# Two cross-attention layers: the second layer's image-prompt probabilities transposed on VectorE and placed by DMA

## The edit

In layer 1 a unit's ip probabilities are no longer transposed on TensorE and copied by ScalarE. VectorE transposes them in 32x32 blocks into `pipT`, and four DMAs of SyncE place them into four rows of `pT`, shared by all heads (so the rows of the value tile shrink from 16 to 4). The value product moves to the start of the slot after. The four heads of a unit share one product buffer, so that one reduction makes their four norms; the Newton iteration becomes one power operation on GpSimd, and the addition of both ip scores moves from VectorE to GpSimd. Layer 1's first two output chunks finish together a slot later, and their stores and loads move with them.

```diff
-    PV_LAG = (6, 7)
+    PV_LAG = (6, 8)
+        def ip_unit(*a):
+            return of(*a, lag=7, count=G, stride=2, layers=(1,))
+        def place_ip(sp, m, par, g, layer):
+            sp.wait_ge(pipT_done, G * (m - B) + g + 1)
+            rows = pT[(par * G + g) % 2][WIN:WIN_IP].rearrange("p h (t q r) -> p (h t) q r", t=NT, r=BLK)
+            for q in range(P // BLK):
+                sp.dma_start(rows[:, :, q, :], pipT[q * BLK:q * BLK + N_IP]).then_inc(ip_in, 16)
...
-        def refine_norm(pool, m, par, g, layer):
...
+        def ip_logits(pool, m, par, g, layer):
...
+            nc.gpsimd.tensor_tensor(rnorm[:], norm2[:], neg_half[:], ALU.pow).then_inc(rnorm_done, 1)
...
+            nc.gpsimd.tensor_tensor(dot[:], dot[:], rnorm[:].unsqueeze(2).to_broadcast([P, HT, N_IP]), ALU.mult).then_inc(sem_done, 1)
...
+            nc.gpsimd.tensor_tensor(logit[:], att[:, g].rearrange("p h t n -> p (h t) n"), dot[:], ALU.add).then_inc(logit_done, 1)
...
                     if isinstance(n, int) and n == B and slot > G:
                         load_w1(sp, 1, slot - G - 1)
+                    if ip := ip_unit(n, par, cur, prev, slot):
+                        place_ip(sp, *ip)
                     if slot >= 6 and has_prev:
                         store_out(sp, n - 1, 1 - par, slot - 6, prev)
...
-                    if ipu:
-                        act.wait_ge(it_ready, G * (ipu[0] - B) + ipu[2] + 1)
-                        nc.scalar.activation(pT[(ipu[1] * G + ipu[2]) % 2][WIN:WIN_IP],
-                                             o_ps[WIN:WIN_IP, :].unsqueeze(1).to_broadcast([HG * N_IP, HG, S]),
-                                             ACT.Copy).then_inc(it_copied, 1)
...
+            def context_norm(m, mp, g, layer):
...
+                nc.vector.tensor_reduce(norm2[:], prod[:, :, 0:L_TEXT], AX.X, ALU.add).then_inc(norm_done, 1)
+                dve.wait_ge(norm_done, 2 * q + 1)
+                nc.vector.tensor_scalar(norm2[:], norm2[:], EPS * EPS, None, ALU.max).then_inc(norm_done, 1)
...
             def ip_back(m, mp, g, layer):
...
+                nc.vector.tensor_tensor(pip[:, 0:HT * N_IP].rearrange("p (a n) -> p a n", n=N_IP), logit[:],
+                                        ip_den[:].unsqueeze(2).to_broadcast([P, HT, N_IP]), ALU.mult).then_inc(pip_done, 1)
+                dve.wait_ge(pip_done, q + 1)
...
+                nc.vector.transpose(pipT[:], pip_blocks).then_inc(pipT_done, 1)
...
                     if su:
                         softmax_front(*su)
-                    if not ipu and (u := pv_unit(*a)):
+                    if u := pv_unit(*a):
                         split_o_lo(*u)
+                    if u := ip_unit(*a):
+                        ip_back(*u)
                     if su:
                         key_sums(*su)
+                        key_sums_inverse(*su)
...
-            def transpose_ip(m, mp, g, layer):
-                pe.wait_ge(pip_done, 2 * (G * (m - B) + g) + 2)
-                pe.wait_ge(o_lo, G * m + g)
-                for t in range(NT):
-                    mm = nc.tensor.transpose(o_ps[0:WIN_IP, t * P:(t + 1) * P], pip[:, t, :], ident[:])
-                mm.then_inc(it_ready, 1)
...
             def values_product(m, mp, g, layer):
                 pe.wait_ge(t_copied, 10 * m + 2 * g + 2)
...
-                    pe.wait_ge(it_copied, G * (m - B) + g + 1)
+                    pe.wait_ge(ip_in, 16 * (P // BLK) * (G * (m - B) + g + 1))
```

More of the change, by code:

```diff
@@ L47 @@
 WIN = 96
-WIN_IP = WIN + HG * N_IP
+WIN_IP = WIN + N_IP
+BLK = 32
 E_PAD = WIN - L + 1
@@ L537, in attention_block @@
         gm = sb("gm", [P, WIN])
[L538 to L549, removed]
+        HT = HG * NT
+        prod = sb("prod", [P, HT, L])
+        norm2 = sb("norm2", [P, HT])
+        rnorm = sb("rnorm", [P, HT])
+        neg_half = sb("neg_half", [P, HT])
+        att = sb("att", [P, G, HG, NT, N_IP])
+        dot = sb("dot", [P, HT, N_IP])
+        logit = sb("logit", [P, HT, N_IP])
+        ip_max = sb("ip_max", [P, HT])
+        ip_den = sb("ip_den", [P, HT])
+        pip = sb("pip", [P, HT * N_IP + BLK - N_IP])
+        pipT = sb("pipT", [P, HT, BLK])
         e = sb("e", [P, G, E_ROW])
@@ L629, in norm_unit, with outputs_of @@
             return of(*a, lag=6, count=G, stride=2, layers=(1,))
+        def ip_unit(*a):
+            return of(*a, lag=7, count=G, stride=2, layers=(1,))
+        def outputs_of(slot, prev, has_cur):
+            if not has_cur:
+                return range(KC) if slot == G + 1 else ()
+            if prev == 0:
+                return [slot - G] if slot >= G else []
+            return {6: [0, 1], 7: [2], 8: [3], 9: [4]}.get(slot, [])
         def first(m, i=0):
@@ L701, in load_values @@
             if layer == 1:
[L702 to L706, removed]
+                sp.dma_start(val[WIN:WIN_IP, :], values_ip.rearrange("(b n) c -> b n c", n=N_IP)[b]).then_inc(valip_in, 16)
+        def place_ip(sp, m, par, g, layer):
[3 more added lines that the diff above has]
+                sp.dma_start(rows[:, :, q, :], pipT[q * BLK:q * BLK + N_IP]).then_inc(ip_in, 16)
         def values_count(m, layer):
@@ L729, in normalise @@
             nc.gpsimd.tensor_tensor(v, v, r.unsqueeze(3).to_broadcast([P, 2, HG, keys_of(layer)]), ALU.mult).then_inc(prob_done, 1)
-        def refine_norm(pool, m, par, g, layer):
[L733 to L755, removed]
+        def ip_logits(pool, m, par, g, layer):
+            q = G * (m - B) + g
+            pool.wait_ge(norm_done, 2 * q + 2)
+            if not first(m - B, g):
+                pool.wait_ge(sem_done, q)
+            nc.gpsimd.tensor_tensor(rnorm[:], norm2[:], neg_half[:], ALU.pow).then_inc(rnorm_done, 1)
+            pool.wait_ge(rnorm_done, q + 1)
+            pool.wait_ge(dot_done, q + 1)
+            nc.gpsimd.tensor_tensor(dot[:], dot[:], rnorm[:].unsqueeze(2).to_broadcast([P, HT, N_IP]), ALU.mult).then_inc(sem_done, 1)
+            pool.wait_ge(sem_done, q + 1)
+            pool.wait_ge(att_done, 10 * (m - B) + 2 * g + 2)
+            if not first(m - B, g):
+                pool.wait_ge(pipT_done, q)
+            nc.gpsimd.tensor_tensor(logit[:], att[:, g].rearrange("p h t n -> p (h t) n"), dot[:], ALU.add).then_inc(logit_done, 1)
         block = ctx.enter_context(nc.Block())
@@ L778, in half @@
                         sp.dma_start(tail_res[c], xs[prev][n - 1 - B * prev, c]).then_inc(tail_in, 16)
+                    for slot in range(SLOTS):
+                        if ip := ip_unit(n, par, cur, prev, slot):
+                            place_ip(sp, *ip)
                     for c in range(KC):
@@ L799, in half @@
                         load_keys(sp, n + 1, g, nxt)
-                    if slot == 5 and has_prev and has_cur:
+                    if slot == 5 + (prev or 0) and has_prev and has_cur:
                         sp.wait_ge(pv_ready, G * n)
@@ L809, in half @@
                         load_w1(sp, 1, slot - G - 1)
+                    if ip := ip_unit(n, par, cur, prev, slot):
+                        place_ip(sp, *ip)
                     if slot >= 6 and has_prev:
                         store_out(sp, n - 1, 1 - par, slot - 6, prev)
-                    if slot >= 5 and slot < 8 and has_prev:
-                        load_res(sp, n - 1, 1 - par, slot - 3, prev)
+                    if has_prev and 5 + prev <= slot < 8 + prev:
+                        load_res(sp, n - 1, 1 - par, slot - 3 - prev, prev)
                 if isinstance(n, int) and n == B:
@@ L903, in half, with copy_dot @@
                         split_x_hi(n + 1, slot - G, 1 - par)
[L904 to L916, removed]
+            def copy_dot(m, mp, g, layer):
+                q = G * (m - B) + g
+                act.wait_ge(prod_done, HG * q + HG)
+                if not first(m - B, g):
+                    act.wait_ge(logit_done, q)
+                nc.scalar.activation(dot[:], prod[:, :, L_TEXT:L], ACT.Copy).then_inc(dot_done, 1)
             def evac_o(m, mp, g, layer):
@@ L959, in key_sums_inverse, with context_product @@
                 nc.vector.reciprocal(den[:, 1, :], den[:, 0, :]).then_inc(rden_done, 1)
-            def context_norm(m, mp, i, layer, hh):
+            def context_product(m, mp, i, layer, hh):
                 g, hp = divmod(i, 2)
                 h = 2 * hp + hh
[L965 to L984, removed]
-                nc.vector.tensor_scalar(norm2[two][:], norm2[two][:], EPS * EPS, 0.5, ALU.max, ALU.mult).then_inc(seed_step, 1)
-                if not (isinstance(r, int) and G * r + g < 2):
-                    dve.wait_ge(dotn_done, G * r + g - 1)
-                dve.wait_ge(seed_step, c + 1)
-                nc.vector.tensor_scalar(y[two][:].bitcast(I32), norm2[two][:].bitcast(I32), 1, None,
-                                        ALU.arith_shift_right).then_inc(seed_step, 1)
-                dve.wait_ge(seed_step, c + 2)
```

(140 more changed lines are left out.)

142 lines of the change are left out of this document (37 added, 105 removed).

## The program it belongs to

```python
# layer 1 (the second)
scores_t = einsum('bhsd,bhtd->bhst', q, k_t) * attn_scale
probs_t = softmax(scores_t)                                   # 77 text keys
text_out = einsum('bhst,bhtd->bhsd', probs_t, v_t)
attn_scores = einsum('bhsd,bhnd->bhsn', q, k_ip) * attn_scale # 4 ip keys
qsem = _l2norm(einsum('bhst,bte->bhse', probs_t, text_ehs))
sem = einsum('bhse,bne->bhsn', qsem, _l2norm(ip_ehs))
probs_ip = softmax(attn_scores + SEM_SCALE * sem) * spatial_mask[None, None, :, None]
out = (text_out + einsum('bhsn,bhnd->bhsd', probs_ip, v_ip)) @ W_out + b_out + residual
```

## Baseline

| what | value |
| --- | --- |
| median of 3 runs (lowest, highest) | 1364.56 us (1356.24, 1368.15) |
| span of the profiled execution | 1369.3 us |
| mean granted TensorE clock | 0.986 |
| busy over the whole span: PE, DVE, ACT, POOL | 93%, 66%, 43%, 32% |
| busy in 1000 to 1100 us (layer 1): PE, DVE, ACT, POOL | 92.25, 77.31, 45.91, 38.64 us |
| units of layer 1 in 800 to 1340 us | 31 |
| mean of the four operations that end the ip softmax (L1018, L1020, L1022, L1028) | 208, 253, 175, 225 ns |

### Profiler output for the unedited kernel

The page is one execution under the profiler, slowest core; times in us unless marked ns, Lnnn a source line. Parts: engine busy times, 40 slices in busy tenths (PEclk is TensorE's granted clock), DMA queues, the critical chain, the costliest instruction groups (busy, mean ns, idle before and its releaser), DMA issues.

```text
span 1369.3 us, 24499 instructions
## 1 busy us (share of the span) xinstructions
PE 1279.6 (93%) x7925; PEld 1057.2 (77%) x7925; DVE 909.3 (66%) x1853; ACT 590.3 (43%) x980; POOL 443.9 (32%) x912
## 2 busy tenths in 40 slices
PE   7989988999999999999999899898998989989987
PEld 7988986777777777777877777687776877777764
DVE  3425337666666666665787787777877778778773
ACT  3324315444444444444444444444444444444442
POOL 1211004333232333323343443434434334343331
PEclk9999999999999999999999999999999999999999
DMA  8978932132231322235161211212212022120121
GB/s 252 146 275 201 274 105 59 44 107 67 85 90 51 107 64 87 90 90 165 43 182 28 79 39 41 77 37 51 66 32 87 22 66 67 25 85 19 46 70 39
DMA packets 108701, 121.80 MB, mean 89 GB/s; under 512 B 54123, under 2 KB 72539, under 8 KB 108319
## 3 DMA queue, kind: packets, MB, share of 16 engines
q1 hardware_dynamic: 103807, 98.24, 26.4%
q0 software_dynamic: 4768, 22.02, 5.0%
HBM read 82.95 MB, written 37.26 MB: 88 GB/s over the span
## 4 chain that ended last, share of the span: by engine, by line
PE 40%; issue 22%; POOL 16%; DVE 5%; ACT 1%; POOLq 1%; DVEq 0%; ACTq 0%
PE a_proj_ps L1185 23%; PE a_s_ps L1099 6%; PE a_t_ps L1119 5%; POOL a_e L729 4%; PE a_o_ps L1162 4%; POOL x_hl L721 3%; POOL a_yx L744 2%; POOL a_dot L753 2%; POOL a_y L748 2%; POOL a_yx L742 2%; POOL a_yx L746 2%; PE a_g_ps L1135 1%; DVE a_fused L1004 1%; PE a_o_ps L1144 1%; DVE a_prod L976 1%
## 5 line engine op out<-in xcount | busy, mean ns | idle before, releaser
L729 POOL TENSOR_TENSOR a_e<-a_e,a_den 128x616 f32<-128x616 f32 (+1 forms) x160 | 191.5, 1197 | 613.0 <-DVE a_den L959 613.0
L1185 PE MATMUL a_proj_ps<-x_hl,wq_hl 128*128 128x512 f32 x1200 | 310.0, 400 | 3.2 <-PEq L118 3.2
L1185 PE MATMUL a_proj_ps<-a_o_hl,wo_hl 128*128 128x512 f32 x1155 | 303.6, 402 | 4.1 <-DVE a_o_hl L932 4.1
L1185 PEld LDWEIGHTS a_proj_ps<-x_hl,wq_hl 128*128 128x128 f32 x1200 | 218.4, 190 | 53.4 <-issue 15.2
L1185 PEld LDWEIGHTS a_proj_ps<-a_o_hl,wo_hl 128*128 128x128 f32 x1155 | 208.6, 190 | 55.0 <-issue 13.4
L876 ACT ACTIVATE a_pT<-a_t_ps 96x1024 f32<-96x1024 f32 x160 | 162.8, 1018 | 103.1 <-PE a_t_ps L1119 103.0
L950 DVE TENSOR_REDUCE a_den<-a_e 128x8 f32<-128x616 f32 (+1 forms) x160 | 124.5, 778 | 116.3 <-ACT a_e L894 116.3
L1135 PEld LDWEIGHTS a_g_ps<-a_gm,a_pT 96*128 96x128 f32 x1280 | 167.8, 193 | 25.0 <-DVE a_prod L976 9.6
L942 DVE TENSOR_REDUCE a_row_max<-a_s_ps 128x8 f32<-128x616 f32 (+1 forms) x160 | 124.6, 779 | 86.9 <-PE a_s_ps L1099 86.9
L1099 PE MATMUL a_s_ps<-a_key_bd,a_q_hl 128*128 128x308 f32 x960 | 176.8, 320 | 4.0 <-DVE a_q_hl L1058 3.4
L1119 PEld LDWEIGHTS a_t_ps<-a_ident,a_e 128*96 128x96 f32 x1280 | 141.9, 129 | 48.3 <-issue 36.8
(11 more groups left out here) (100 smaller groups left out, 1232.7 us busy)
## 6 DMA issues: line engine op xcount, KB each, us to landing
a_res<-xT SPq DMA_DIRECT2D x40, 256.0 KB, 3.2
x1T<-a_outs SPq DMA_DIRECT2D x40, 256.0 KB, 3.2
a_xraw<-x1T SPq DMA_DIRECT2D x40, 256.0 KB, 2.8
a_xraw<-xT SPq DMA_DIRECT2D x35, 256.0 KB, 2.8
a_res<-x1T SPq DMA_DIRECT2D x35, 256.0 KB, 2.9
outT<-a_outs SPq DMA_DIRECT2D x35, 256.0 KB, 3.1
keys<-kst SPq DMA_DIRECT2D x40, 154.0 KB, 9.9
a_key_bd<-keys SPq DMA_DIRECT2D x320, 19.2 KB, 2.2
```

The costliest lines, as they stand in the source:

```text
L729: nc.gpsimd.tensor_tensor(v, v, r.unsqueeze(3).to_broadcast([P, 2, HG, keys_of(layer)]), ALU.mult).then_inc(prob_done, 1)
L1185: mm = nc.tensor.matmul(bank, w[:, a, k, c * P:(c + 1) * P], rhs[:, b, k, :], start=(k == 0 and a == b == 0), stop=(k == k_of - 1 and a == 1))
```

## A guess before measuring

The prediction took TensorE to bound layer 1 and summed minus 67, plus 38, 68 and 23, minus 10 to about 50 us slower: 1415 us, between 1360 and 1460, with chances faster 0.2, same 0.1, slower 0.7.

## On the chip

New time over old: 1.107, so slower.

The change makes the kernel slower: 1505.23 us median (1502.37 to 1511.01, 4 runs) against 1361.45 us for the kernel before (4 runs, one more than in the table ahead of the prediction), a ratio of 1.107 (95% interval 1.103 to 1.110). The profiled execution took 1509.2 us, with a mean granted TensorE clock of 0.925 where it was 0.986.

The account below looks back on a forecast made before the run.

Parts of the forecast that it names:

- Bound by TensorE in layer 1, waits decide: Layer 1: TensorE sets the pace, busy 92 of 100 us; VectorE, ScalarE and GpSimd are relieved but not the limit.
- The wait of an ordinary unit: Value product opening TensorE's slot: last placed row lands 1.6 us after it could start, 38 us over some 24 units.
- The units held back by the x load: Slots 5 and 7: placement stands behind the next x load, TensorE waits 5.3 us in about 13 units, 68 us.
- The clock: Transposes and scores after a long wait on TensorE: about 1.8 us slower each time, 23 us more.
- The saving: Layer 1's ip probability transposes and their waits on TensorE: at most 67 us less over 40 units.
- The drain: End of the kernel, without Newton steps: gives back some 10 us.
- The strongest rival: Placements land before the slot ends, x load leaves early enough: most of 67 us kept, about 1310 us; faster 0.2.

## Looking back

### Why the prediction was right in direction and far off in size

The main cause: the value product, which now opens a slot on TensorE, waits for a DMA whose data VectorE finishes 5 us into the slot before. In layer 1 these waits are 135 us of idle time. After most of them TensorE's clock falls, and by TensorE's rows (an estimate: half of the matmul time at half clock) the slow matmuls lose another 69 us. What the change takes away, 45 us of waits for the transposes and 24 us of work, is much less. With the placement taken away the kernel took 0.967 of the time before, with the same placement issued earlier 0.988, and as changed 1.107.

The prediction added up to some 50 us more; layer 1 got 151 us longer. Of the 100 us between them, 46 us lie in the clock, 28 us in the waits for the placement and 27 us in a wait of the Gram product that the prediction did not have.

- **Bound by TensorE in layer 1, waits decide:** right. VectorE and ScalarE were relieved of 10 points of busy share each, and nothing came of it. GpSimd, said to be relieved too, was not: it was busy for 276 us of layer 1 before and 282 us after.
- **The wait of an ordinary unit, forecast at 1.6 us:** right within 0.3 us, since most are 1.9 us, but partly by luck, because two parts of the sum were off and nearly cancelled. A placement's issue takes mostly 0.64 to 0.73 us, not the 0.34 us of an x load, and the first issue comes 4.4 us before the product instead of 3.3 us; but TensorE's slot had itself grown, from 6.95 us to 7.75 us where it was read, in part since a Gram product waits in it. Where the loop goes back, two of the waits are 2.8 and 3.3 us. In all 24 ordinary units wait 48 us, where 38 us were forecast.
- **The units held back by the x load, forecast at 5.3 us in 13 units:** right. The waits are 5.6 to 6.2 us, 72 us in 12 units of the six steady halves. With the placement put ahead of the x load the ratio fell from 1.107 to 1.072, some 47 us. Not forecast were 8 us ahead of the layer's first value product and 6 us ahead of its last.
- **The clock, forecast at 23 us:** the step that failed most. The prediction let only the 13 held-back units lower the clock, for 1.8 us each, and put the ordinary units at nothing. By the rows the 12 held-back units of the steady halves lose 27 us, near the term. But 20 of the 24 ordinary waits are followed by matmuls at half clock too, and these lose 46 us: value products, transposes and scores there take up to twice as long. In all, 159 us of layer 1's matmul time ran at 1.2 GHz instead of 2.4 GHz, against 20 us before, which makes 69 us more lost, three times the term. With useless matmuls laid into the waits, the clock stayed at 0.986 and the kernel gained some 47 us while it waited for the same transfers, so most of the loss that the rows show is time that counts.
- **The saving, forecast at 67 us:** about right in size, but a wait elsewhere was put at nothing. The waits of the transposes were 45 us of layer 1 and are gone, and the work at full clock fell by 24 us. Against that the Gram product now waits for VectorE, some 0.7 us a unit, 29 us over the layer where it was 2 us. So even without any placement the whole change won only 3.3% of 1371 us, 45 us. By the code's order VectorE now multiplies a head's Gram product behind the reciprocal and, in every second slot, behind the end of the ip softmax; that this order makes the wait was not tested by itself.
- **The drain, forecast to give back 10 us:** the last half and the drain took 155 us instead of 132 us. Without the placement they took 125 us, 7 us less than before, so the term was near by itself. What it left out is that waits for the placement stand there too, one of 6.0 us ahead of the last value product, and 39 us of matmul time at half clock.
- **The strongest rival, that the placement lands before the slot ends (1310 us):** it describes what the kernel could have been. With the ip softmax ended 2.8 us into the slot and the placement first in SyncE's order the kernel took 1352 us, against 1368 us before on that chip.
- **The power on GpSimd:** it is 2.9 us long for 128x16 elements, where a multiplication takes 0.22 us, and it stands in the profile's chain with 6% of the span. With a multiplication in its place the ratio stayed at 1.108, so it costs nothing here. In a unit of the trace the scores that hang on it were ready 4.4 us before VectorE took them up.

The Trainium skill ("TensorE: Matmul & The Clock Gate", section "What's actually happening") says that the throttled state is the default and activity releases it, and gives two states, 1.2 and 2.4 GHz. The traces agree in that the granted clock is only ever 0.5 or 1.0, and that work in the waits kept it at 0.986 where it had been 0.925.

With the placement issued earlier the time lies 2 points above that without any. In the two traces layer 1 differs by 25 us: 8 us more wait of the Gram product (34 us instead of 26 us), 7 us more wait ahead of the value product, mostly 6 us ahead of the last one, and 10 us more lost to the clock. What is left open is what each of the three moves that bring the placement earlier is worth, and which part of VectorE's order makes the Gram product wait.

### What to carry to other kernels

A transfer between two engines must be priced at the place where its last byte is awaited: list when its source is ready, what stands ahead of it in the issuing queue, its issues one by one, and its landing, and compare the end with the start of the consumer, not with the length of the stage. Where TensorE is the bound, ask of each short wait whether it also lowers the clock: here waits of mostly 1.9 to 6.2 us, one in nearly every unit, were 135 us of idle time and some 69 us of slow matmuls behind them. List, too, what a new order does to the waits of neighbours, as to the Gram product here. A reorder that lets the source finish before the other work of its slot can be worth more than all of the operations that a change removes.

### What was not expected of the hardware

- A power operation on GpSimd over 128x16 elements takes 2.91 us, a multiplication of the same shape 0.22 us.
- Four small placements of 8 KB, in runs of 128 bytes, take 2.8 us to issue one after the other, and where TensorE waits for them 4.4 to 4.6 us pass from the first issue to the start of the matmul that waits for all. An x load of 256 KB is issued in 0.34 us. The trace's semaphore updates are five for each placement, 800 for 160, four of them spread over the time in which data lands. The Trainium skill ("DMA: Bandwidth & Descriptors", section "Why a DMA increments its semaphore by 16 and not by 1") says that a transfer issued this way runs on as many engines, up to 16, as divide the slowest dimension of both sides, each engine counting its own end, and that the issuing sequencer writes the remainder at once. The trace agrees: with 4 partitions that is four engines and one write.
- A matmul of two 128x128 f32 operands ran as two instructions of 0.114 us, where each transpose with a moving tile of 128x128 is one.
